# A recommendation kernel's gathers: tile 14 by single lines, tiles 12 and 13 spread between columns

### What is the reference?

```python
e = fm_emb[f_ix, idx]; s = e.sum(axis=1)
fm_out = fm_bias + lin_w[f_ix, idx].sum(axis=1) + 0.5 * ((s * s).sum(axis=-1) - (e * e).sum(axis=(1, 2)))
d = dnn_emb[f_ix, idx].reshape(B, F * E)
h = relu(relu(d @ W1 + b1) @ W2 + b2)
y = sigmoid((stack([fm_out, (h @ W3 + b3)[:, 0]], axis=1) @ Wf + bf)[:, 0])
```

### What was edited?

All four gathers of tile 14 are now made one row at a time (512 DMAs): 296 by SyncE (with a wait and a branch after 96 of them), 104 by ScalarE before its other work, and 112 by ScalarE in units 2 to 29, one unit of loading 28 addresses and then five per unit. The eight gathers of tiles 12 and 13 follow columns 31 to 38, one behind each, and their unit comes behind column 38, ahead of column 39's. The branch on the left-over count and the arithmetic in it move from VectorE (unit 11) to GpSimd, after its last gather; SyncE reads the count too and releases TensorE. TensorE adds the left-over sums where a half opens, for all halves. The load of the W1 windows is one DMA instead of 17.

```diff
-    SINGLES = [(SINGLE_TILE, i) for i in range(3)]
+    SINGLES = [(SINGLE_TILE, i) for i in range(DIRECT)]
+    BY_SP, SP_AHEAD, ACT_FIRST = 296, 96, 104
     BATCH = 32
-    BY_ACT = 32
+    PER_UNIT, UNIT_BATCH = 5, 28
...
-    PAUSES = {19: [8, 9], 29: [10, 11], 39: [12, 13], COLS - 1: [14]}
+    PAUSES = {19: [8, 9], 29: [10, 11], COLS - 1: [14]}
+    THIN = {31 + n: (TILES - 4 + n // DIRECT, n % DIRECT) for n in range(2 * DIRECT)}
...
+        if c in THIN:
+            FETCHES += [("direct", *THIN[c])]
+            UNITS += [("direct", NH - 2, [])] if THIN[c] == (TILES - 3, DIRECT - 1) else []
...
-            fetch_singles(sp, 0, P - BY_ACT)
+            numbers = [sp.alloc_register(f"number{b}") for b in range(BATCH)]
+            fetch_singles(sp, 0, SP_AHEAD, numbers)
+
+            sp.wait_ge(left_zeroed, 1)
+            sp.wait_ge(left_known, 1)
+            left = sp.value_load(left_i[0:1, 0:1], min_val=0, max_val=B * S)
+            with sp.If(left > 0):
+                sp.wait_ge(left_filled, 1)
+            sp.sem_inc(left_ready, 1)
+            fetch_singles(sp, SP_AHEAD, BY_SP, numbers)
...
+                add_left()
+            gp.sem_inc(left_filled, 1)
...
-                if k == LEFT_AT:
-                    dve.wait_ge(left_zeroed, 1)
-                    left = dve.value_load(left_i[0:1, 0:1], min_val=0, max_val=B * S)
-                    with dve.If(left > 0):
-                        add_left()
-                    dve.sem_inc(left_ready, 1)
...
-                if k in FINAL[:LATE]:
-                    last = add_left(FINAL.index(k), True)
...
-            for i, f in enumerate(LOWS):
-                act.dma_start(w1_win[TERMS:X_ROWS, i, 0:D1], W1[f * E:(f + WIN) * E, :]).then_inc(w1_loaded, 16)
+            windows = bass.AP(W1.tensor, W1.offset, [[D1, WIN * E], [E * D1, len(LOWS)], [1, D1]])
+            act.dma_start(w1_win[TERMS:X_ROWS, :, 0:D1], windows).then_inc(w1_loaded, 16)
...
-            fetch_singles(act, P - BY_ACT, P)
+            numbers = [act.alloc_register(f"number{b}") for b in range(BATCH)]
+            fetch_singles(act, BY_SP, BY_SP + ACT_FIRST, numbers)
...
+            def fetch_between(k):
+                batch, n = divmod(k - BETWEEN_FROM, BATCH_UNITS)
+                at = BY_SP + ACT_FIRST + batch * UNIT_BATCH
+                if n == 0:
+                    load_bytes(act, numbers[:UNIT_BATCH], at)
+                else:
+                    for b in range(PER_UNIT * (n - 1), UNIT_BATCH if n == BATCH_UNITS - 1 else PER_UNIT * n):
+                        fetch_single(act, numbers[b], at + b)
+
             for k in range(NEAR):
                 put(k)
                 keep(k)
+                if BETWEEN_FROM <= k < BETWEEN_TO:
+                    fetch_between(k)
```

More of the change, by code:

```diff
@@ L58, in deepfm_kernel @@
     FIRST = 2
+    ROUND = float(1 << 23)
     assert V < KEY and CELLS * KEY < 1 << 24 and TILES % (2 * HT) == 0 and HT * P <= 256
@@ L71, in deepfm_kernel @@
     LOWS = sorted({low(c, h) for c, h in VISITS})
+    assert LOWS == list(range(len(LOWS)))
     assert all(GSTEP * (h // 2) <= c < GSTEP * (h // 2) + GCOLS for c, h in VISITS)
@@ L95, in deepfm_kernel @@
     SINGLE_TILE = TILES - 2
-    SINGLES = [(SINGLE_TILE, i) for i in range(3)]
+    SINGLES = [(SINGLE_TILE, i) for i in range(DIRECT)]
     assert (1 + F * V) * ROW < 1 << 24
+    BY_SP, SP_AHEAD, ACT_FIRST = 296, 96, 104
     BATCH = 32
-    BY_ACT = 32
+    PER_UNIT, UNIT_BATCH = 5, 28
+    BETWEEN = len(SINGLES) * P - BY_SP - ACT_FIRST
+    BATCH_UNITS = 1 + -(-UNIT_BATCH // PER_UNIT)
+    assert BETWEEN % UNIT_BATCH == 0
+    assert all(n % 4 == 0 for n in (BY_SP, SP_AHEAD, ACT_FIRST, BATCH, UNIT_BATCH))
     PAIR = 2
@@ L103, in deepfm_kernel @@
     EARLY = 4
-    PAUSES = {19: [8, 9], 29: [10, 11], 39: [12, 13], COLS - 1: [14]}
-    assert sum(PAUSES.values(), []) == list(range(HT * EARLY, TILES - 1))
+    PAUSES = {19: [8, 9], 29: [10, 11], COLS - 1: [14]}
+    THIN = {31 + n: (TILES - 4 + n // DIRECT, n % DIRECT) for n in range(2 * DIRECT)}
+    assert sum(PAUSES.values(), []) == [*range(HT * EARLY, TILES - 4), TILES - 2]
     FETCHES, UNITS, waiting = [], [], []
@@ L127, in deepfm_kernel @@
     CLOSES = [max(k for k in range(N) if h in halves_of[k]) for h in range(NH)]
-    LEFT_AT = 11
-    LATE = 4
+    FINISH_FROM = 12
     FINAL = []
     for h in range(NH - 1):
-        FINAL += [max([CLOSES[h]] + [k + 2 for k in FINAL[-1:]] + [LEFT_AT + 1])]
+        FINAL += [max([CLOSES[h]] + [k + 2 for k in FINAL[-1:]] + [FINISH_FROM])]
     FINAL += [N - 3, N - 1]
@@ L142, in deepfm_kernel @@
     BEYOND = len(PARTS) - 3
+    BETWEEN_FROM = 2
+    BETWEEN_TO = BETWEEN_FROM + BATCH_UNITS * (BETWEEN // UNIT_BATCH)
+    assert BETWEEN_TO <= NEAR
     assert FINAL[BEYOND] == NEAR - 1 and all(k + 3 < NEAR for k in FINAL[:BEYOND])
     assert all(UNITS[k][0] == "visits" for k in range(NEAR, NEAR + 3))
-    assert all(FINAL[h] < OPENS[h + 4] for h in range(NH - 4)) and OPENS[LATE] > LEFT_AT + 1
+    assert all(FINAL[h] < OPENS[h + 4] for h in range(NH - 4))
     AHEAD = 4
@@ L263, in deepfm_kernel @@
         half_no = sb("half_no", [P, NG, CELLS])
-        left_place = sb("left_place", [P, NG, CELLS], U32)
-        left_col = sb("left_col", [P, NG, CELLS], U32)
+        left_place = sb("left_place", [P, NG, CELLS])
+        left_col = sb("left_col", [P, NG, CELLS])
         left_a = sb("left_a", [P, NG, CELLS])
@@ L268, in deepfm_kernel @@
         left_c = sb("left_c", [P, NG, CELLS])
+        left_t = sb("left_t", [P, NG, CELLS])
         left_low = sb("left_low", [P, NG, CELLS])
@@ L352, in deepfm_kernel @@
         left_stepped = sem("left_stepped")
-        left_added = sem("left_added")
+        left_filled = sem("left_filled")
         sample_made = sem("sample_made")
@@ L373, in deepfm_kernel, with load_bytes, fetch_single, fetch_singles @@
         row_bytes = rows_dram.rearrange("n r -> (n r)").unsqueeze(0).bitcast(U8)
-        def fetch_singles(engine, start, stop):
-            numbers = [engine.alloc_register(f"number{b}") for b in range(BATCH)]
-            for j, (t, i) in enumerate(SINGLES):
+        def load_bytes(engine, numbers, first):
+            for j in range(first // P, (first + len(numbers) - 1) // P + 1):
                 engine.wait_ge(single_made[j], 16)
[L379 to L384, removed]
+            engine.load(numbers, single_at[:, first:first + len(numbers)])
+        def fetch_single(engine, number, r):
+            j, p = divmod(r, P)
+            t, i = SINGLES[j]
+            byte = bass.RuntimeValue.of_register_unchecked(number, min_val=0, max_val=4 * F * V * ROW)
+            engine.dma_start(direct[p:p + 1, t, i, :].bitcast(U8), row_bytes[:, bass.ds(byte, 4 * ROW)]
+                             ).then_inc(single_landed[j], 16)
+        def fetch_singles(engine, start, stop, numbers):
+            for first in range(start, stop, len(numbers)):
+                n = min(len(numbers), stop - first)
+                load_bytes(engine, numbers[:n], first)
+                for b in range(n):
+                    fetch_single(engine, numbers[b], first + b)
         def await_direct(engine, t, fields):
@@ L443, in fetch, with left_step, left_settle, by_cell @@
                                              ).then_inc(semaphore, 16)
+            left_steps = [0]
+            def left_step(ins):
+                ins.then_inc(left_stepped, 1)
+                left_steps[0] += 1
+            def left_settle():
+                gp.wait_ge(left_stepped, left_steps[0])
+            def by_cell(t):
+                return t[:].rearrange("p (g d) f q -> p g (d f q)", d=2)
+            def over_halves(table):
+                return table[:].rearrange("p f q -> p (f q)").unsqueeze(1).broadcast_to([P, NH, HCELLS])
@@ new lines, in by_half, with add_up, add_left @@
+            def by_half(t):
+                return t[:].rearrange("p g (d k) -> p (g d) k", d=2)
+            def add_up(out, terms):
+                w = E // 2
+                while w > 1:
+                    left_step(nc.gpsimd.tensor_tensor(terms[..., 0:w], terms[..., 0:w], terms[..., w:2 * w], ALU.add))
+                    left_settle()
+                    w //= 2
+                left_step(nc.gpsimd.tensor_tensor(out, terms[..., 0:1], terms[..., 1:2], ALU.add))
+            def add_left():
+                left_step(nc.gpsimd.tensor_scalar(left_place[:], places[:], 1 / P, (P - 1) / (2 * P), ALU.mult, ALU.add))
+                left_settle()
+                gp.wait_ge(left_tables_made, 2)
+                left_step(nc.gpsimd.tensor_scalar(left_col[:], left_place[:], ROUND, ROUND, ALU.add, ALU.subtract))
+                left_step(nc.gpsimd.tensor_scalar(left_c[:], half_no[:], -PACE / 4, float(-1 - 4 * FIRST), ALU.mult,
+                                                  ALU.add))
+                left_settle()
+                left_step(nc.gpsimd.tensor_scalar(left_t[:], left_col[:], 4.0, None, ALU.mult))
```

(98 more changed lines are left out.)

### What did one profiled run look like?

How to read it: one execution, slowest core, us unless ns; L and a number is a source line. 1 busy time by engine, 2 the same in 40 slices (tenths; PEclk the granted TensorE clock), 3 DMA queues, 4 the chain that set the end, 5 groups by cost and what they waited for, 6 DMA issues and landing times.

```text
span 144.8 us, 2583 instructions
## 1 busy us (share of the span) xinstructions
PE 82.1 (57%) x453; PEld 56.9 (39%) x454; DVE 112.6 (78%) x423; ACT 35.1 (24%) x76; POOL 102.5 (71%) x120
## 2 busy tenths in 40 slices
PE   0020000011311303898995798999979999299893
PEld 0000000010211202665773566667556767175551
DVE  3899999999999999998991997977949974237140
ACT  3300300000000000343231145344442343114541
POOL 5777777777777777777777777777777777777500
PEclk9999999999999999999999999999999999959985
DMA  3143211111111111111111111111111111111100
GB/s 79 13 65 62 41 15 19 17 15 15 15 14 15 17 13 15 17 19 15 14 16 17 14 17 14 14 15 16 14 14 16 17 12 14 23 14 14 14 5 2
DMA packets 8104, 2.82 MB, mean 19 GB/s; under 512 B 6238, under 2 KB 8062, under 8 KB 8084
## 3 DMA queue, kind: packets, MB, share of 16 engines
q0 software_dynamic: 3392, 1.80, 12.8%
q10 hardware_dynamic: 2928, 0.44, 1.7%
q1 hardware_dynamic: 1764, 0.38, 1.5%
HBM read 2.60 MB, written 0.01 MB: 18 GB/s over the span
## 4 chain that ended last, share of the span: by engine, by line
POOL 41%; DVE 27%; issue 15%; PE 10%; DMA 3%; ACT 1%; POOLq 0%; SPq 0%; DVEq 0%
POOL pool L441 26%; POOL direct L441 14%; DVE to_slot L666 7%; PE sums L997 3%; DVE rests L530 3%; DVE moved L670 3%; DMA idx<-in_r_idx 2%; DMA direct<-in_rows,direct_row 2%; PE xt L954 2%; DVE top_place L526 1%; DVE top_key L526 1%; PE xt L942 1%; PE sums L981 1%; DVE sums L664 1%; PE end_bank L1011 1%
## 5 line engine op out<-in xcount | busy, mean ns | idle before, releaser
L441 POOL DMA_INDIRECT direct<-in_rows,direct_row x60 | 56.9, 948 | 19.1 <-issue 18.0
L441 POOL DMA_INDIRECT pool<-in_rows,pool_row x45 | 42.7, 949 | 13.7 <-issue 13.4
L954 PE MATMUL xt<-to_sample,pool 128*114 128x256 f32 x106 | 28.3, 390 | 3.4 <-DVE pool L834 3.4
L997 PE MATMUL sums<-x,w_win 114*82 114x256 f32 x106 | 28.7, 389 | 0.1
L1109 ACT COPY x<-xt 114x512 f32<-114x512 f32 (+3 forms) x37 | 19.1, 519 | 37.4 <-PE xt L954 26.2
L813 DVE TENSOR_SCALAR to_sample<-tables,sample 128x256 f32<-128x256 f32 x53 | 25.1, 474 | 0.0
L954 PEld LDWEIGHTS xt<-to_sample,pool 128*114 128x114 f32 x106 | 17.6, 177 | 10.4 <-issue 6.7
L997 PEld LDWEIGHTS sums<-x,w_win 114*82 114x82 f32 x106 | 16.1, 155 | 6.1 <-ACT x L1109 0.6
L867 DVE TENSOR_SCALAR fm_line<-sums,fm_scale,fm_shift 18x256 f32<-18x256 f32 (+1 forms) x9 | 4.6, 511 | 12.3 <-PE sums L981 5.0
L942 PE MATMUL xt<-ident,direct_wide 128*114 128x128 f32 x32 | 7.4, 362 | 11.6 <-DVE direct_wide L850 9.4
L828 DVE TENSOR_TENSOR pool<-tables,pool 128x192 f32<-128x192 f32 (+1 forms) x27 | 9.5, 350 | 5.3 <-issue 3.0
(11 more groups left out here) (156 smaller groups left out, 115.2 us busy)
## 6 DMA issues: line engine op xcount, KB each, us to landing
direct<-in_rows SPq DMA_DIRECT2D x288, 0.1 KB
direct<-in_rows ACTq DMA_DIRECT2D x96, 0.1 KB
direct<-in_rows,direct_row POOLq DMA_INDIRECT x60, 2.5
pool<-in_rows,pool_row POOLq DMA_INDIRECT x45, 2.5
w_win<-in_W ACTq DMA_DIRECT2D x17, 24.0 KB
idx<-in_r_idx SPq DMA_DIRECT2D x1, 208.0 KB, 2.6
w_rows<-in_W SPq DMA_DIRECT2D x1, 88.0 KB
single_at<-single_byte SPq DMA_DIRECT2D x3, 0.5 KB, 3.8
```

The lines of the kernel that those rows point to most:

```text
L441: nc.gpsimd.indirect_dma_start(out=rows, out_offset=None, in_=rows_dram, in_offset=bass.IndirectOffsetOnAxis(ap=numbers, axis=0)).then_inc ...
L954: last = nc.tensor.matmul(xt[k % 2][0:X_ROWS, j * SPAN:(j + 1) * SPAN], lhsT=pool[:, v, TURN], rhs=to_sample[:, m % AHEAD, j, :], start=Tr ...
L997: last = nc.tensor.matmul(sums(h, all_rows, HT * h, HT), lhsT=w1_win[:, LOWS.index(low(c, h)), :], rhs=x[k % 2][0:X_ROWS, j * SPAN:(j + 1) ...
```

### How fast was the old version?

| | |
|---|---|
| median of three runs | 145.0 us (144.88 to 145.49) |
| profiled execution: own time, span | 146.58 us, 144.8 us |
| busy TensorE, VectorE, ScalarE, GpSimd | 57%, 78%, 24%, 71% |
| granted clock of TensorE, mean | 0.973 |
| chain of waits: GpSimd, VectorE, issue, TensorE | 41%, 27%, 15%, 10% |
| single-row DMAs by SyncE, by ScalarE | 288, 96 |
| gathers by GpSimd, direct and column | 61, 45 |

### Did it help?

Run time went up by 2.7%.

The change makes the kernel slower: 150.9 us median of four runs (149.25 to 152.06) against 145.12 us (144.88 to 145.49), ratio 1.0274 with an interval of 1.0204 to 1.0345. Two of the four runs fell into a second, slower state, at 152.05 and 152.06 us, and the ratio leaves them out. The profiled execution is the fastest of the four, 149.25 us with a span of 147.5 us.

A forecast was written before the change was run, and what follows sets the result against it. The prediction took GpSimd's gather issue, one every 1.25 us, and TensorE working up what arrives to set the pace, with a closing chain of TensorE and ScalarE. Sum: 145.0 less 0.6 gives 144.4 us, range 142.9 to 147.2.

The forecast's parts named there:

- The sum over the closing stretch: TensorE from column 38 spread: turns 0.96, 0.5, 0.96, first products 0.86, 0.86, 0.5, 0.86, left-over terms 0.4; together 5.9 us.
- starting point, 123.9 us: Time when column 38 is spread, from which the prediction added up TensorE's remaining turns and products.
- 129.8 instead of 130.4, 0.6 us won: TensorE's turn before the end was to start at 129.8 us instead of 130.4: 0.6 us won, if the clock stays up.
- 122.9 us: Kernel before: the block of eight gathers for tiles 12 and 13 ends at 122.9 us and lands 2.4 us later.
- a risk of 2 us: TensorE's clock dropping in the thinner stretch would cost 2 us.
- the likeliest case: Whole kernel: 145.0 less 0.6 gives 144.4 us; faster by over 0.5% was given 0.41, within 0.5% 0.27.
- The VectorE branch gives only slack: VectorE's branch cost 2.98 us idle at 76.7 to 79.7 us; TensorE recovers it before the end, so removal gives only slack.
- The price on ScalarE's queue: 112 fetches between copies, 0.33 us each, five per unit 1.64; with loads 46 us in 28 units having about 64.
- The strongest way to the other side: ScalarE's fetches delay h1 and x copies by up to 1.6 us, units take 2.8: 147 us; slower by over 0.5%: 0.32.
- GpSimd's 1.25 us: GpSimd saves 1.25 us on tile 14, which only keeps the closing chain of TensorE and ScalarE free.

### Why was the prediction wrong?

The main cause of the outcome: with the eight gathers of tiles 12 and 13 spread behind columns 31 to 38, the rows of these columns come later (column 38's gather starts at 120.26 us instead of 111.64), and TensorE waits for them twice. When the last of these gathers has landed, the turns of columns 37 to 39 and the products of columns 35 to 38 are still to be made; with the gathers in a block behind column 39, TensorE did this work while the block was being fetched. That costs 2.7 us: with TensorE's waits filled by dummy matmuls, which keep its clock full, the changed kernel took 147.76 us, and the same kernel with the gathers in a block, its wait filled too, 145.05 us. The second cause is the clock. TensorE is granted 0.67 on average in 124 to 129 us, behind its second wait, which makes 149.5 us out of 147.76.

- **The sum over the closing stretch was the step that failed.** The prediction counted 5.9 us of TensorE work from the turn of columns 37 and 38 to the turn of columns 40 and 41. With dummies in the waits, so at full clock, it took 7.75 us. The turns and products were sized rightly (about 0.9 us a full one, 6.0 together). Two terms were missing: 1.43 us for a third-layer step and a wait for ScalarE's copy of tiles 12 and 13, which stands in ScalarE's queue behind a sigmoid that itself waits for that third-layer step, and 0.3 us for a wait on the copy of x. (ScalarE's fetches between units are 0.2 us of this: with the spread order put alone on the kernel before, the stretch took 7.52 us.) Its starting point, 123.9 us, was good (123.85).
- **The other side of the comparison was wrong too.** "129.8 instead of 130.4, 0.6 us won" set a turn at full clock beside a turn of one profiled execution that ran behind its wait at 0.66 of the clock. That execution took 146.58 us, and the 0.6 was subtracted from the median of 145.0. With the block order at full clock the turn comes at 129.25 and the kernel takes 145.05. Beside that, even the prediction's own 129.8 was a loss: of the 2.35 us between 129.25 and the measured 131.60, about 0.5 were in its sum unseen and 1.8 are what the sum lacked. A small misreading changed nothing: 122.9 us is where the last gather of the block starts, not where it ends, and the 2.4 us to its landing count from there.
- **The clock was named as a risk of 2 us, and left out of the likeliest case.** It cost 1.7 us here by the times of the kernels (149.5 against 147.76): the turn behind the second wait (2.54 us) took 1.82 us to the next product instead of 0.93. It cost 3.0 us where the block order was put back alone and TensorE waited 4.93 us (148.02 against 145.05 us with that wait filled). The Trainium skill, "TensorE: Matmul & The Clock Gate", Part 1, says that the slow clock is the default state and that activity lifts it; the two filled variants agree, since matmuls whose results nobody reads gave 1.7 and 3.0 us back.
- **"The VectorE branch gives only slack" was right, but the slack wasn't harmless.** Without the 2.98 us stall TensorE worked off its backlog 1.6 us earlier in the block order and then waited for the same gathers, 4.93 us instead of 2.73. That the stall's removal is the reason is argued; a branch put back over a single memset cost VectorE no visible time and so couldn't test it (147.58 us, with a wait of 4.73 us).
- **The price on ScalarE's queue was sized nearly rightly and isn't the cause.** Five fetches took 1.50 us instead of 1.64, and without all 112 of them the kernel still took 149.25 and 149.29 us (149.25 and 149.74 with them). The strongest way to the other side, named as ScalarE's lag with 147 us, was the wrong mechanism: that its 147 us lie nearer to the measured time than the forecast does is luck.
- **GpSimd's 1.25 us was indeed off the path.** Its last gather started 1.34 us earlier (134.02 against 135.36), and the last tile was turned later than before all the same (141.65 against 138.75 us).

### What carries over to other kernels?

A queue whose pace is fixed decides by its order what work is left behind its last items. Interleaving moved useful work out of the backlog, which would have hidden the slow block, into the closing stretch; before reordering, list all that stands between the last delivery and the end, with the small steps of other engines' queues. Compare a planned schedule with a profile only after its own time is set beside the median, and check the granted clock on both sides. It may also be that an upstream stage made faster slows a kernel, if the matmul engine then only waits longer for the same transfer and loses its clock; that is argued here and not shown.

### What did the runs show of the hardware beside this?

- **Landing of gathers.** With ScalarE and SyncE both issuing one-row DMAs, GpSimd's gathers took longer from issue to landing than with SyncE alone. In 62 to 90 us, from the view of DMA issues (median us to landing last), the changed kernel had

```profile
pool<-in_rows,pool_row POOLq DMA_INDIRECT x15, 3.0
direct<-in_rows,direct_row POOLq DMA_INDIRECT x8, 3.3
```

and without ScalarE's fetches between units

```profile
pool<-in_rows,pool_row POOLq DMA_INDIRECT x15, 2.4
direct<-in_rows,direct_row POOLq DMA_INDIRECT x8, 2.4
```

The kernel before has 2.4 us for both too. It cost nothing in that stretch, where TensorE had a backlog. With the gathers of tiles 12 and 13 in a block, the last of them took 3.10 us against 2.44 in the kernel before, and TensorE, which waited for it, went on 0.5 us later. ScalarE had made its last fetch by then (122.08 us), and SyncE was still fetching (to 128.3 us, in the kernel before to 123.8), so what held that gather up is open. The Trainium skill, "DMA: Bandwidth & Descriptors", section "SWDGE vs HWDGE vs iDMA", says that both kinds of DMA go to the same DMA engines, each of which takes turns between its queues; the numbers agree with it, though no run here shows the turns themselves.

- **Length of a wait and what follows.** A wait of 1.87 us (the spread order alone on the kernel before) left the clock at 1.00. One of 2.54 us, with TensorE busy for 2.18 of the 5 us from 116 to 121 us, was followed by 0.67 over 5 us, and one of 4.93 us by 0.50. The wait of 2.84 us at 116 us, with TensorE busy for 4.41 of the 5 us from 111 to 116 us, left the clock full; the kernel before, with TensorE busy for all of the 5 us from 116 to 121 us, waited 2.73 us and then had 0.66. So neither the length of the last wait nor how busy TensorE was ahead of it tells it here.
- **A branch that isn't taken.** Over the whole left-over computation it cost VectorE 2.98 us of idle time; over one memset none was to be seen.
